# Graph attention layer: GpSimd's subtraction ordered behind VectorE's exponent shifts

**Trace summary.** How to read it: one execution, slowest core, us unless ns; L and a number is a source line. 1 busy time by engine, 2 the same in 40 slices (tenths; PEclk the granted TensorE clock), 3 DMA queues, 4 the chain that set the end, 5 groups by cost and what they waited for, 6 DMA issues and landing times. The chain is left out here.

```text
span 4026.0 us, 78544 instructions
## 1 busy us (share of the span) xinstructions
PE 3717.7 (92%) x20988; PEld 3127.7 (78%) x20988; DVE 2511.0 (62%) x7699; ACT 2019.1 (50%) x5055; POOL 997.3 (25%) x1370
## 2 busy tenths in 40 slices
PE   3699999999929999999999969999996899999997
PEld 1599999999829999999999946666664677777775
DVE  9666666666575555555555567777775566666665
ACT  0466666666524454444544446666663343443442
POOL 0333331000042222222222233333332122222221
PEclk9999999999959999999999979999998999999998
DMA  1234343333222222222222234444444323323320
GB/s 64 63 137 134 134 141 131 136 131 136 108 80 83 87 86 88 83 83 89 84 89 84 77 121 132 133 132 131 132 135 118 102 89 101 104 89 99 104 83 35
DMA packets 236893, 419.86 MB, mean 104 GB/s; under 512 B 34730, under 2 KB 116778, under 8 KB 236858
## 3 DMA queue, kind: packets, MB, share of 16 engines
q1 hardware_dynamic: 190138, 293.91, 23.0%
q10 hardware_dynamic: 24896, 84.03, 5.3%
q0 software_dynamic: 21824, 41.50, 3.5%
HBM read 254.25 MB, written 188.37 MB: 110 GB/s over the span
## 5 line engine op out<-in xcount | busy, mean ns | idle before, releaser
L1321 PE MATMUL ps_h<-w_next,features_t_parts 128*128 128x346 f32 (+2 forms) x7680 | 1545.7, 347 | 0.0
L1321 PEld LDWEIGHTS ps_h<-w_next,features_t_parts 128*128 128x128 f32 x7680 | 1238.2, 189 | 109.7 <-issue 53.0
L1120 ACT ACTIVATE features_t<-ps_t,bias_c 128x128 f32<-128x128 f32 x1296 | 370.6, 369 | 279.5 <-PE ps_t L1315 272.8
L739 PE MATMUL ps_h<-w,x_norm_t 128*128 128x346 f32 x2844 | 466.5, 321 | 1.6 <-DVE x_norm_t L648 1.6
L1062 POOL TENSOR_TENSOR features_t_parts<-features_t,features_t_parts 128x512 fp32r<-128x512 f32 x160 | 204.1, 1276 | 1052.0 <-ACT features_t_parts L1127 1052.0
L739 PEld LDWEIGHTS ps_h<-w,x_norm_t 128*128 128x128 f32 x2844 | 458.1, 189 | 8.4 <-issue 1.9
L1106 ACT ACTIVATE weights_steep<-ps_b,exponent_shifts 128x64 f32<-128x64 f32 x656 | 215.7, 329 | 490.3 <-DVE exponents L1218 490.3
L1205 DVE TENSOR_REDUCE edge_max<-ps_b 128x4 f32<-128x256 f32 x164 | 68.8, 420 | 398.1 <-PE ps_b L1291 398.1
L1243 DVE SCALAR_TENSOR_TENSOR state<-state,base_scale,ps_a 128x256 f32<-128x256 f32 x648 | 266.9, 472 | 1.9 <-PE ps_a L1307 1.9
L1927 PE MATMUL ps_rot<-g_xn_t,wq 128*128 128x512 f32 x960 | 244.9, 405 | 14.9 <-DMA g_xn_t<-x_norm_t_parts 14.9
L1962 PE MATMUL ps_rot<-mix_out_w,g_q_parts 128*128 128x512 f32 x960 | 243.3, 402 | 1.7
(11 more groups left out here) (353 smaller groups left out, 5893.6 us busy)
## 6 DMA issues: line engine op xcount, KB each, us to landing
state<-h_table SPq DMA_DIRECT2D x166, 520.0 KB, 3.5
h_table<-next_rows SPq DMA_DIRECT2D x80, 520.0 KB, 2.7
h_table<-h_rows ACTq DMA_DIRECT2D x79, 520.0 KB
g_xn_t<-x_norm_t_parts SPq DMA_DIRECT2D x80, 512.0 KB, 6.1
x_norm_t_parts<-x_norm_t ACTq DMA_DIRECT2D x79, 512.0 KB, 3.5
x_sum_rows<-x_sums SPq DMA_DIRECT2D x82, 256.0 KB
gnn_out<-next_rows SPq DMA_DIRECT2D x80, 256.0 KB, 2.1
x_sums<-x_sum SPq DMA_DIRECT2D x79, 256.0 KB, 3.0
```

Of the source, the lines that this page charges most:

```text
L739: last = e.matmul(o, xt[:, p, a, k * P:(k + 1) * P], w[:, b, k, c0:c1], start=(k == 0 and n == 0), stop=(k == KD - 1 and n == 2))
L1120: last = e.activation(ff[:, j, b * P:(b + 1) * P], pst[:, b * P:(b + 1) * P], ACT.Relu, bias=bcol[:, 4 * j + b:4 * j + b + 1])
L1321: last = e.matmul(out, ft[:, p, a, k * P:(k + 1) * P], w[:, b, k, c0:c1], start=(k == 0 and n == 0), stop=(k == KH - 1 and n == 2))
```

**Starting point.**

| what | value |
|---|---|
| median of three runs | 4026.35 us |
| the profiled execution's own time | 4027.59 us |
| its span in the profile | 4026.0 us |
| TensorE (PE) busy | 3717.7 us, 92% |
| VectorE (DVE) busy | 2511.0 us, 62% |
| ScalarE (ACT) busy | 2019.1 us, 50% |
| GpSimd (POOL) busy | 997.3 us, 25% |
| from 2600 to 2700 us: PE, DVE, ACT, POOL busy | 96.69, 76.65, 61.48, 37.77 us |

**Task.**

```python
def gat_conv(x, src, dst, W, a_src, a_dst, bias):
    h = (x @ W).reshape(n, H, C)                      # H=4, C=256
    al_s = jnp.einsum('nhc,hc->nh', h, a_src)
    al_d = jnp.einsum('nhc,hc->nh', h, a_dst)
    e = jax.nn.leaky_relu(al_s[src] + al_d[dst], NEG_SLOPE)
    emax = jax.ops.segment_max(e, dst, num_segments=n)
    w = jnp.exp(e - emax[dst])
    denom = jax.ops.segment_sum(w, dst, num_segments=n)
    alpha = w / denom[dst]
    out = jax.ops.segment_sum(h[src] * alpha[:, :, None], dst, num_segments=n)
    return out.reshape(n, H * C) + bias

h = jax.nn.relu(gat_conv(x, src, dst, W1, a_src1, a_dst1, b1))
h = jax.nn.relu(gat_conv(h, src, dst, W2, a_src2, a_dst2, b2))
return h @ Wfc + bfc
```

**Change tried.** In the second layer alone, GpSimd's `second_low` of item i also waits until `e_ready` has reached `i * 3 + 9`, that is, until VectorE has finished the exponent shifts and exponents of item i+2. `wait_apart` is a wait followed by an increment of a semaphore that nobody reads.

```diff
         def second_low(i, p):
             wait_apart(e, S["second_hi"], i + 1, S["pool_apart"])
+            if not first:
+
+                wait_apart(e, S["e_ready"], i * 3 + 9, S["pool_apart"])
             e.tensor_tensor(ft[:, p, 1, D:HC], ff[:, 1, :], ft[:, p, 0, D:HC].bitcast(f32), ALU.subtract).then_inc(S["second_ready"], 1)
```

**Predicted.** TensorE was taken as nearly saturated, with a ring beside it that the change closes: 0.94 us an item, 80 times, is 75 us, including the 30 us stall. Forecast 4100 us, range 4050 to 4165.

**After the run.** Run time went up by 3.2%.

The kernel after the change takes 4153.34 us (median of four runs, 4153.08 to 4159.77), the kernel before, run beside it, 4026.44 us. The ratio is 1.032, with a 95% interval of 1.0304 to 1.0336. With some 80 items in the layer that is 127 / 80 = 1.59 us an item. The trace has the same number beside it: between 2500 and 3000 us the gathers of the kernel before follow each other every 9.01 us on average (56 of them from 2504.0 to 2999.3), those of the kernel after every 10.61 us (48 from 2499.4 to 2997.9).

The account below looks back on a forecast made before the run.

Parts of the forecast that it names:

- a ring: Second layer's loop: shifts, subtraction, index copy, gather, next preparation lose their slack; each item 0.94 us late, 75 us over 80.
- TensorE's wait for the low parts: Second layer, before the last three of nine products: about 30 us alone over 80 items, included in the 75 us.
- The stall's size: TensorE needs low parts at about 2711.75, gets them at 2712.1: 0.35 to 0.4 us per item.
- the prediction's own sum: Low parts ready at shifts' end 2710.79 + 0.05 + 1.27 = 2712.1; needed about 2711.75, for products starting at 2710.17.
- the gather's landing: GpSimd's gather lands 3.2 us from its issue; if counted from the issue's end, 1.1 us more per item, near 4190 us.
- The prediction's 5.77 us: Path from the shifts' end through subtraction, index copy and gather to landing, against 4.83 us until the preparation before.
- The hand-over of 0.05: Delay from the end of VectorE's shifts to GpSimd's subtraction, taken as 0.05 us.
- The set-up: GpSimd's index copy and gather set-up between subtraction and gather issue, taken as about 1.25 us.
- The other side: VectorE's short operations, without GpSimd beside them, and the combining come earlier, hiding the waits: about 4012 us; faster 0.04.

**Why the prediction was right, and where its size was off.**

The forecast was 4100 us, 4050 to 4165, with 0.92 for slower; 4153.34 us was measured.

**The main cause.** The added wait closes a ring: VectorE's exponent shifts, GpSimd's subtraction, the index copy and gather behind it in program order, the preparation of the gathered rows, and the next shifts. In the kernel before, the preparation began 4.83 us after the previous shifts; in the kernel after it cannot, because that path takes 6.38 us (the mean of 47 items). That is 1.54 us more, and 0.05 us more of VectorE's own work follows; eighty times the sum is the 127 us. With TensorE freed from waiting for the subtraction's result (it multiplied other low parts in their place) and the wait for the shifts kept, the kernel took 4154.01 us against 4153.34 us, so all of the loss was still there.

**Right: the stall that shows is not the one that costs.** The prediction gave TensorE's wait for the low parts 30 us if alone, and counted it inside the ring, not on top. That it does not add to the ring was right. The 64.3 us that the page shows as TensorE's idle time behind the subtraction are where the ring's delay surfaces, since removing that wait moved idle time to other hand-overs and left the time.

**The stall's size was too small.** With subtraction and gather at their old places, and TensorE alone held back until one of ScalarE's later exponentials was done, the kernel took 57 us more (4085.53 against 4028.16 us). That moment is 0.2 us later than the one in the kernel after, so some 42 us is an estimate of the stall's own cost. The prediction read the stall, 0.35 to 0.4 us, in one half of the loop body only. In the other half the kernel before starts its nine products at 2700.82, so by the prediction's own sum the last three want their operand at about 2702.40 and get it at 2702.14 + 0.05 + 1.27 = 2703.46, 1.06 us later:

```profile
2700.82 2.36 PE L1321 MATMUL ps_h<-w_next,features_t_parts 128*128 128x512 f32 x9
```

The kernel after has 0.48 us of stall in the one half and 1.15 us in the other.

**The step that was off: the gather's landing.** The prediction took 3.2 us from issue to landing out of the trace of before, though the change moves the gather. It moves it onto the 520 KB load of the next tile's rows: issued 1.9 to 2.6 us apart before, within 0.1 us after. The landing then took 3.8 us. With the load halved to 260 KB it took 3.3 us, and the whole kernel 4114.40 instead of 4153.34 us. With the load put 3.6 us behind the gather it took 2.9 us. That last run alone has no load near the gather: in the kernel before a 256 KB load was issued 0.04 to 0.5 us ahead of it, so its 3.2 us was already the landing beside a neighbour. The Trainium skill, DMA: Bandwidth & Descriptors, section "Issuing engines are not separate DMA queues", says that transfers started by different engines end up on the same 16 DMA engines and interleave. By that rule a load that SyncE issues can delay a gather that GpSimd issues beside it, and the four landings (2.9, 3.2, 3.3 and 3.8 us, in the order of what is issued beside the gather) agree.

**The other terms.** The prediction's 5.77 us were 0.05 for the hand-over, 1.27 for the subtraction, 1.25 for index copy and set-up, and 3.2 for landing. Over the 47 items the trace has 0.19, 1.28, 1.01 and 3.91 us, together 6.38 but for rounding. The hand-over of 0.05 is that of ScalarE, which starts 0.04 us behind the same operation of VectorE; GpSimd starts 0.19 us behind it. The set-up was read too long, from an item where the gather also waited for TensorE's weighted sums. These two nearly cancel. Of the 0.71 us on the last term 0.6 is the landing, and 0.1 the step from the landing to VectorE's start, to which the prediction gave nothing. With the 0.05 us that VectorE's own work takes longer, the miss is 0.66 us an item, the 53 us between 4100 and 4153.

**The other side did not happen.** The rival was that VectorE's short operations run faster without GpSimd beside them. One does: a copy that ended with GpSimd's subtraction took 0.22 to 0.24 us in every second item before, and takes 0.17 us in every item after. But from the preparation to the end of the shifts VectorE needs 3.86 and 4.56 us in the two halves of the loop after the change, against 3.82 and 4.51 before: nothing was gained.

**What stays open.** Half a load brings back 39 us. What the ring would cost with no load beside the gather wasn't measured, since moving the load far enough made it the last wait (4206.72 us, with 1.54 us an item of waiting for it). In that run the path from the shifts to the preparation took 5.5 us; an estimate from it is 0.7 us an item more than before, some 57 us. With the same added instructions, but a wait that was always met, the kernel took 4033.12 us in one execution, some 5 us more than without them. Its trace puts them into a short copy of VectorE that ends only with GpSimd's subtraction (0.37 to 0.39 us in every second item, where the kernel before had 0.22 to 0.24). More runs would have to confirm the time.

**What to carry to other kernels.**

Before ordering an operation behind another engine's event, follow what stands behind it in its own queue: here the delayed subtraction mattered less than the gather that followed it, since that gather fed the very event that was waited for. Compare the time that this path had before the change (4.83 us here) with the sum of its links after it (6.38 us). And take a transfer's landing time only for the place where it was measured: when a change moves it, look at which other transfer is issued at the new place. Where a loop body has two halves, read a stall in both. A long wait in the profile is not the cause until a run without it is faster.

**What the runs showed of the hardware.**

VectorE's last operation on the shifts ended at 2710.27 in the kernel after; ScalarE, waiting on it, started at 2710.31 and GpSimd at 2710.46, so the same event showed at GpSimd 0.15 us later. In all 47 items between 2500 and 3000 us GpSimd started 0.18 to 0.19 us behind it.

A gather of at most 128 rows of 2,080 bytes landed in 2.9 us with no load issued within 2.9 us of it, in 3.2 us with a 256 KB load issued up to 0.5 us ahead of it, in 3.3 us beside a 260 KB load and in 3.8 us beside the 520 KB load. The 520 KB load itself landed in 3.4 to 3.5 us in either place.

A 128x4 float32 copy of VectorE took 0.17 us by itself. Where it started before the end of a GpSimd subtraction of 128x512 elements, it ended 0.01 to 0.04 us after that subtraction, and took 0.22 to 0.24 us in the kernel before and 0.37 to 0.39 us where the subtraction ran later.
